# A cross-attention and expert kernel whose first tile's prologue is put in another order, with key emptying moved from VectorE to ScalarE

### What is the reference?

```python
def attention(queries, keys, values):            # 2 x 2048 tokens, 77 context rows, 16 heads of 32
    q = (queries @ Wq.T + bq).reshape(B, L, H, E)
    k = (keys @ Wk.T + bk).reshape(B, S, H, E)
    v = (values @ Wv.T + bv).reshape(B, S, H, E)
    attn = softmax(einsum('blhe,bshe->bhls', q, k) * scale)
    return einsum('bhls,bshe->blhe', attn, v).reshape(B, L, H * E) @ Wo.T + bo

def ffn(h):                                      # 2048 experts, 4 heads, 64 keys a side, top 8
    sim = einsum('btphn,hkpn->pbthk', (h @ Wq).reshape(b, t, 2, H, 64), keys)
    sc, ix = top_k(sim, 8)
    scores, pk = top_k(all 64 sums of a head, 8)
    w = silu(einsum('btd,bthkd->bthk', h, down_embed[idx])) * softmax(scores)
    return silu(h @ Wg + bg) * (h @ Wu + bu) @ Wd + bd + einsum('bthk,bthkd->btd', w, up_embed[idx])

x = x + attention(layernorm(x), ctx, ctx)
x = x + ffn(layernorm(x))
```

### Which lines change?

In the first tile the rows of x have a semaphore each, and each row's statistics and root are taken on their own. The flips (transposes) of the first norm use four banks (6, 7, 4, 5) and come ahead of the query weights' split; those of the second norm use banks 4, 5, 0, 1. The key product of the first context comes behind the second query group instead of the second flip, and both contexts' keys are emptied from the banks by ScalarE instead of VectorE. The four similarities stand among the second norm's rows and wait for their own row; output and similarity products wait for their weights piece by piece. Of the nine steps of the first row's retrieval four stay in the prologue, and five go beside the first blocks. The column biases have a semaphore of their own and are loaded earlier.

```diff
+RETRIEVED = 4
 def attention_pieces(i):
-    out += [("stats", i, 0, t) for t in range(TT)]
-    out += [("root", i, 0, 0, TT)] + [("centre", i, 0, t) for t in range(TT)] + [("wq", i, 0), ("wq", i, 1)]
-    out += [("flip", i, 0, t) for t in range(TT)]
-    out.append(("pause", i))
+    if i == 0:
+        for t in range(TT):
+            out += [("stats", i, 0, t), ("root", i, 0, t, t + 1)]
+            if t:
+                out.append(("centre", i, 0, t - 1))
+        out.append(("centre", i, 0, TT - 1))
+        out += [("flip", i, 0, t) for t in range(TT)] + [("wq", i, 0), ("wq", i, 1)]
+    else:
...
     if i == 0:
-        for t in range(TT):
-            out.append(("out", i, t))
-            if t:
-                out.append(("centre", i, 1, t - 1))
-            out.append(("root", i, 1, t, t + 1))
-        out += [("flip", i, 1, 0), ("centre", i, 1, TT - 1), ("flip", i, 1, 1), ("w2", i, 0), ("flip", i, 1, 2), ("w2", i, 1),
-                ("flip", i, 1, 3), ("w2", i, 2), ("w2", i, 3)]
+        out += [("out", i, 0), ("root", i, 1, 0, 1), ("out", i, 1), ("centre", i, 1, 0), ("root", i, 1, 1, 2),
+                ("out", i, 2), ("centre", i, 1, 1), ("root", i, 1, 2, 3), ("centre", i, 1, 2), ("out", i, 3),
+                ("flip", i, 1, 0), ("w2", i, 0), ("root", i, 1, 3, 4), ("w2", i, 1), ("w2", i, 2), ("w2", i, 3),
+                ("flip", i, 1, 1), ("centre", i, 1, 3), ("flip", i, 1, 2), ("sim", i, 0), ("sim", i, 1),
+                ("flip", i, 1, 3), ("sim", i, 2), ("sim", i, 3)]
+        return out
...
     def background():
-        yield from retrieval(0, 1)
+        yield from retrieval(0, RETRIEVED)
...
+        def flip_bank(i, half, t):
+            return (((6, 7, 4, 5), (4, 5, 0, 1))[half] if i == 0 else (6, 7, 6, 7))[t]
...
-                sp.dma_start(xt[0][:, t, :], x_v[0][:, t, :]).then_inc(x_in[0], 16)
+                sp.dma_start(xt[0][:, t, :], x_v[0][:, t, :]).then_inc(x0_in[t], 16)
...
             def out(i, t):                               # TensorE
-                    pe.wait_ge(plane_low, split_at(i, "wo", KD - 1))
...
                 for k in range(KD):
+                    if t == 0:
+                        pe.wait_ge(plane_low, split_at(i, "wo", k))
...
             def sim(i, t):                               # TensorE
+                if i == 0:
+                    pe.wait_ge(z_low, TT + t + 1)
...
-                    pe.wait_ge(plane_low, split_at(i, "w2", KD - 1))
...
                 for k in range(KD):
+                    if t == 0:
+                        pe.wait_ge(plane_low, split_at(i, "w2", k))
...
                 beside([key])
-                if key == ("flip", 0, 0, 1):
+                if key == ("q", 0, 1):
                     keys_of(0)
...
-            def empty_keys(b_, g):                       # VectorE
-                    last = v.tensor_scalar(kbd[b_][rows, col:col + S], bank[g][rows, 0:S],
-                                           bk_c[g][rows, :], None, ALU.add)
+            def empty_keys(b_, g):                       # ScalarE
+                    last = a.activation(kbd[b_][rows, col:col + S], bank[g][rows, 0:S], ACT.Identity, bias=bk_c[g][rows, :])
...
-                elif key == ("w2", 0, KD - 1):           # VectorE
+                elif key == ("sim", 0, 0):
+                    retrieve(0, 0, 0)
+                elif key == ("flip", 0, 1, TT - 1):
                     prepared()
                     split_first(0)
                     split_first(1)
-                elif key == ("sim", 0, 0):
-                    for j in range(len(RET_COST)):
+                    for j in range(1, RETRIEVED):
                         retrieve(0, 0, j)
```

More of the change, by code:

```diff
@@ L52, in attention_pieces @@
         out += [("keys", i), ("vals", i)]
-    out += [("stats", i, 0, t) for t in range(TT)]
-    out += [("root", i, 0, 0, TT)] + [("centre", i, 0, t) for t in range(TT)] + [("wq", i, 0), ("wq", i, 1)]
-    out += [("flip", i, 0, t) for t in range(TT)]
-    out.append(("pause", i))
+    if i == 0:
[6 more added lines that the diff above has]
+    else:
+        out += [("stats", i, 0, t) for t in range(TT)]
+        out += [("root", i, 0, 0, TT)] + [("centre", i, 0, t) for t in range(TT)] + [("wq", i, 0), ("wq", i, 1)]
+        out += [("flip", i, 0, t) for t in range(TT)]
+        out.append(("pause", i))
     out += [("q", i, g) for g in range(KD)]
@@ L76, in attention_pieces @@
     if i == 0:
-        for t in range(TT):
-            out.append(("out", i, t))
-            if t:
-                out.append(("centre", i, 1, t - 1))
-            out.append(("root", i, 1, t, t + 1))
-        out += [("flip", i, 1, 0), ("centre", i, 1, TT - 1), ("flip", i, 1, 1), ("w2", i, 0), ("flip", i, 1, 2), ("w2", i, 1),
-                ("flip", i, 1, 3), ("w2", i, 2), ("w2", i, 3)]
-    else:
-        out += [("out", i, t) for t in range(TT)]
-        out += [("root", i, 1, 0, TT), ("w2", i, 0), ("centre", i, 1, 0), ("centre", i, 1, 1), ("w2", i, 1),
+        out += [("out", i, 0), ("root", i, 1, 0, 1), ("out", i, 1), ("centre", i, 1, 0), ("root", i, 1, 1, 2),
[4 more added lines that the diff above has]
+        return out
+    out += [("out", i, t) for t in range(TT)]
+    out += [("root", i, 1, 0, TT), ("w2", i, 0), ("centre", i, 1, 0), ("centre", i, 1, 1), ("w2", i, 1),
                 ("centre", i, 1, 2), ("flip", i, 1, 0), ("centre", i, 1, 3), ("flip", i, 1, 1), ("w2", i, 2),
@@ L97, in interleave, with retrieval @@
 def interleave():
-    log, attended, ready = [], set(), set()
-    waiting = [("scatter", 0, 0, k) for k in range(HT)]
+    log, attended, ready, waiting = [], set(), set(), []
     state = {"tile": 0, "spent": 0.0}
-    def retrieval(i, t0=0):
-        for t in range(t0, TT):
+    def retrieval(i, done=0):
+        for t in range(TT):
             for j, cost in enumerate(RET_COST):
+                if t == 0 and j < done:
+                    continue
                 log.append(("retrieve", i, t, j))
@@ L225, in program @@
         stage2_in = [sem(f"stage2_in{i}") for i in range(STAGES)]
+        x0_in, bias_in = [sem(f"x0_in{t}") for t in range(TT)], sem("bias_in")
         x_in, out_out = [sem(f"x_in{i}") for i in range(3)], [sem(f"out_out{i}") for i in range(3)]
@@ L309, in roots_at @@
         def roots_at(i, half, t):
-            return 1 + half * (t + 1) if i == 0 else 1 + TT + 2 * (i - 1) + half + 1
+            return half * TT + t + 1 if i == 0 else 2 * TT + 2 * (i - 1) + half + 1
         planes = []
@@ L337, in program @@
         pe_at = {name: n + 1 for n, name in enumerate(pe_groups)}
[L338 to L341, removed]
+        dve_groups = [("v", b_) for b_ in range(B)] + [("w2", 1), ("w2", 3)]
         dve_at = {name: n + 1 for n, name in enumerate(dve_groups)}
-        act_groups = [("w2", 0), ("w2", 2)]
+        act_groups = [("k", b_, g) for b_ in range(B) for g in range(KD)] + [("w2", 0), ("w2", 2)]
         act_at = {name: n + 1 for n, name in enumerate(act_groups)}
@@ L353, in program @@
         N_PIECES = len(pieces) * 16
-        N_CONST = 4 * 16
+        N_CONST = 3 * 16
         PREPARED = 13
+        def flip_bank(i, half, t):
+            return (((6, 7, 4, 5), (4, 5, 0, 1))[half] if i == 0 else (6, 7, 6, 7))[t]
         def turn_bank(i, c):
@@ L370, in sync_program @@
             for t in range(TT):
-                sp.dma_start(xt[0][:, t, :], x_v[0][:, t, :]).then_inc(x_in[0], 16)
+                sp.dma_start(xt[0][:, t, :], x_v[0][:, t, :]).then_inc(x0_in[t], 16)
             sp.dma_start(plane_of(0, "wq")[:, :, :], wqT).then_inc(plane_in[plane_no(0, "wq")], 16)
+            sp.dma_start(bias_col[:, :], columns).then_inc(bias_in, 16)
             sp.dma_start(cT[:, :, :, :], ctxT).then_inc(ctx_in_sb, 16)
             sp.dma_start(wraw["k"][:, :, :], wkT).then_inc(mat_in["k"], 16)
-            sp.dma_start(bias_col[:, :], columns).then_inc(consts_in, 16)
             for dst, src in ((bv_row, abv), (bo_row, abo), (bd_row, bd)):
@@ L491, in sync_program @@
             prepare(1)
-            sp.wait_ge(pre_dve, dve_at["k", 1, KD - 1])
+            sp.wait_ge(pre_act, act_at["k", 1, KD - 1])
             sp.dma_start(kv_dram[:, 0:NS], kbd[1][:, :]).then_inc(kv_out, 16)
@@ L537, in keys_of @@
                     if b_:
-                        pe.wait_ge(pre_dve, dve_at["k", b_ - 1, g])
+                        pe.wait_ge(pre_act, act_at["k", b_ - 1, g])
                     for k in range(KD):
@@ L555, in fold @@
                 for k in range(KD):
-                    pe.wait_ge(pre_dve, dve_at["k", 1, k])
+                    pe.wait_ge(pre_act, act_at["k", 1, k])
                     for q_ in range(KD):
@@ L562, in flip_rows @@
             def flip_rows(i, half, t):
-                b = 6 + t % 2
+                b = flip_bank(i, half, t)
                 pe.wait_ge(centred, (i * 2 + half) * TT + t + 1)
-                if t > 1:
+                if i == 0:
+                    if half and t > 1:
```

(64 more changed lines are left out.)

### What did one profiled run look like?

How to read it: one execution, slowest core, us unless ns; L and a number is a source line. 1 busy time by engine, 2 the same in 40 slices (tenths; PEclk the granted TensorE clock), 3 DMA queues, 4 the chain that set the end, 5 groups by cost and what they waited for, 6 DMA issues and landing times.

```text
span 2438.1 us, 30342 instructions
## 1 busy us (share of the span) xinstructions
PE 2305.0 (95%) x10216; PEld 1854.6 (76%) x10216; DVE 1739.9 (71%) x3819; ACT 1080.1 (44%) x1600; POOL 1218.0 (50%) x1105
## 2 busy tenths in 40 slices
PE   6679899999999999999999999999999999999999
PEld 4557778777877778777787778878788777877877
DVE  6697757976599665987469676796658966597334
ACT  2334434454344544454344454444544444354333
POOL 2047841777147731676317763177613774157620
PEclk9889999999999999999999999999999999999999
DMA  3534336653476434885258762697437963278933
GB/s 126 214 100 78 71 100 194 122 82 75 125 193 122 79 77 142 184 147 80 59 175 163 106 83 70 202 131 100 79 108 193 130 77 73 83 126 128 94 117 104
DMA packets 160360, 287.08 MB, mean 118 GB/s; under 512 B 49230, under 2 KB 49230, under 8 KB 156750
## 3 DMA queue, kind: packets, MB, share of 16 engines
q1 hardware_dynamic: 127438, 284.56, 54.5%
q0 software_dynamic: 32768, 0.59, 1.0%
HBM read 239.71 MB, written 45.00 MB: 117 GB/s over the span
## 4 chain that ended last, share of the span: by engine, by line
PE 50%; DVE 25%; POOL 11%; issue 9%; ACT 3%; DMA 1%; ACTq 0%; SPq 0%; DVEq 0%; POOLq 0%
PE bank L365 16%; PE bank L367 16%; PE bank L366 16%; POOL routing L1250 11%; PE bank L362 2%; DVE first0L L970 2%; DVE den L822 2%; DVE first1L L970 1%; DVE mx L811 1%; DVE seen L931 1%; DVE gate L989 1%; DVE share L927 1%; DVE same L917 1%; DVE second1L L976 1%; DVE index L868 1%
## 5 line engine op out<-in xcount | busy, mean ns | idle before, releaser
L1250 POOL DMA_INDIRECT routing<-share,place x1024 | 1118.4, 1092 | 749.4 <-issue 368.9
L365 PE MATMUL bank<-zT,first0H 128*128 128x512 f32 x768 | 308.8, 402 | 28.1 <-DVE first0L L970 16.3
L365 PE MATMUL bank<-zT,first1H 128*128 128x512 f32 x768 | 309.7, 403 | 16.0 <-DVE gate L984 10.8
L366 PE MATMUL bank<-zT,first1H 128*128 128x512 f32 x768 | 304.3, 396 | 0.0
L367 PE MATMUL bank<-zT,first1L 128*128 128x512 f32 x768 | 304.2, 396 | 0.0
L367 PE MATMUL bank<-zT,first0L 128*128 128x512 f32 x768 | 303.8, 396 | 0.0
L366 PE MATMUL bank<-zT,first0H 128*128 128x512 f32 x768 | 303.6, 395 | 0.0
L1174 ACT ACTIVATE hid0H<-gate 128x512 fp32r<-128x512 f32 x128 | 80.8, 631 | 407.3 <-PE bank L367 229.7
L1174 ACT ACTIVATE hid1H<-gate 128x512 fp32r<-128x512 f32 x128 | 80.9, 632 | 361.0 <-PE bank L367 181.8
L1242 POOL TENSOR_TENSOR xt<-xt,bd_row 128x512 f32<-128x512 f32 x32 | 49.4, 1546 | 362.3 <-DVE zn L756 351.1
L365 PE MATMUL bank<-second0H,hid0H 128*128 128x512 f32 x512 | 203.3, 397 | 0.0
(11 more groups left out here) (160 smaller groups left out, 4848.6 us busy)
## 6 DMA issues: line engine op xcount, KB each, us to landing
stage<-in_mlp SPq DMA_DIRECT2D x128, 512.0 KB, 8.2
stage<-in_experts SPq DMA_DIRECT2D x256, 256.0 KB, 3.3
routing<-zero SPq DMA_DIRECT2D x64, 512.0 KB, 4.6
stage<-in_mlp SPq DMA_DIRECT2D x128, 256.0 KB, 7.7
dense<-routing SPq DMA_DIRECT2D x128, 256.0 KB, 3.8
routing<-share,place POOLq DMA_INDIRECT x1024
xt<-in_x SPq DMA_DIRECT2D x32, 256.0 KB, 6.5
plane<-in_wqT SPq DMA_DIRECT2D x8, 1024.0 KB, 7.8
```

The costliest lines, as they stand in the source:

```text
L365: pe.matmul(o, lH, rH, start=start, stop=False)
L366: pe.matmul(o, lH, rL, start=False, stop=False)
L1250: g_.indirect_dma_start(out=table[i], out_offset=bass.IndirectOffsetOnAxis(ap=place[i % 2][:, t, k:k + 1], axis=0), in_=share[i % 2][:, t, ...
```

### What were the times without the change?

| what | us |
|---|---|
| time, median of 3 runs (2441.91 to 2444.87) | 2444.42 |
| the profiled execution's own time | 2439.4 |
| its span | 2438.1 |
| TensorE (PE) busy | 2305.0 (95%) |
| VectorE (DVE) busy | 1739.9 (71%) |
| ScalarE (ACT) busy | 1080.1 (44%) |
| GpSimd (POOL) busy | 1218.0 (50%) |

### What was predicted before the run?

VectorE, nearly full from 140 us, often holds TensorE in the first 220 us or so; behind that TensorE bounds the kernel. Front 3, emptying 3, output weights 1 and similarities 4 sum to 11 us, so 2433 us, range 2424 to 2442.

### Did it help?

The kernel now needs 0.7% less time.

| what | before, us | after, us |
|---|---|---|
| time, median of 4 runs | 2444.64 (2441.91 to 2446.94) | 2426.78 (2425.70 to 2430.48) |
| ratio, with its 95% interval | | 0.993 (0.9915 to 0.9945) |
| the profiled execution's own time | 2439.4 | 2430.48 |
| its span | 2438.1 | 2429.2 |
| TensorE busy | 2305.0 | 2305.3 |

The kernel is faster by 17.9 us, with 13 to 21 us inside the interval. In the traces TensorE's busy time is the same, so the gain that they show is idle time of TensorE. The two profiled executions are only 8.9 us apart, because that of before, at 2439.4 us, is faster than all four timed runs of its kernel, and that of after is the slowest of its four: the traces place the gain, and the medians size it.

The account below looks back on a forecast made before the run.

Parts of the forecast that it names:

- the output's waiting: Output product in the prologue: waiting for the output weights piece by piece gives about 1 us.
- the deferred retrieval steps: Five retrieval steps left for the first block keep their VectorE time; no term in the sum of 11 us.
- its end moves with its start: VectorE-bound stretch (19.14 and 19.52 of 20 us busy), where TensorE idles: starting earlier, it ends earlier; no separate term.
- The strongest way to the other side: Deferred steps delay TensorE's first weight remainders and gates; lost overlap with similarities outweighs the gain: 2450 us; slower 0.07.
- The front: Start of the prologue: first query matmul about 17 us instead of 20.7, scores near 33 instead of 36.28: 3 us gained.
- Emptying the keys by ScalarE: Scores: the second sixteen emptying operations, 5 us, leave VectorE while it sets the softmax's pace; counted as 3 us.
- The similarities among the rows: Last residual sum to similarities: split weights and rows start the first near 120 instead of 126.06 us; 4 us at its end.

### Why was the prediction right in direction and too small?

**Main cause.** The changed kernel is 17.9 us faster because TensorE's idle time in the first tile's prologue shrank: in the traces the first block's first matmul came at 128.91 us instead of 139.63, 10.7 us earlier. The two traces end only 8.9 us apart, so they place that much of the gain and no more. The part that the runs show most clearly is the waiting for the split weights piece by piece. With only that undone, in the output product and the first similarity, the kernel took 2436.9 us, a ratio of 0.9959 to before instead of 0.993: about 7 us by the times (the intervals, 0.9944 to 0.9974 and 0.9915 to 0.9945, just touch), and 3.2 + 2.5 = 5.7 us in the traces.

Two terms of the forecast sum were too small: the output's waiting, put at 1 us, and the deferred retrieval steps, put at nothing.

**The first failed step: "waiting for the output weights piece by piece gives about 1".** The output half alone measured 3.2 us. The prediction gave no working for its 1 us. With the whole wait put back, TensorE stood idle 3.31 us ahead of the output product instead of 1.41, which is 1.9 us, and it also lost clock: the first matmuls behind it ran 0.63 us each instead of 0.39, at the 1.2 instead of the 2.4 GHz level (granted clock 0.50 against 1.00 over 3 us), so that the first row of output took 4.35 us instead of 3.06 to its sum. The kernel before has the same 3.31 us of waiting, the same 0.63 us a matmul, and 4.60 us to its sum. The Trainium skill, "TensorE: Matmul & The Clock Gate", Part 1, says that the engine's default state is the throttled one and that activity releases it; by that rule a shorter wait also saves time behind the wait, and the traces agree with these numbers.

**The second failed step: the retrieval steps in the VectorE-bound stretch, of which the prediction said that "its end moves with its start".** It counted no gain for leaving five steps of the first row's retrieval to the first blocks, as VectorE's work stays the same. With all nine steps back in the prologue the time was 2433.58 us (0.995 against 0.993, about 5 us), and from 120 to 230 us TensorE waited 18.7 us for the gates instead of 9.8: what stands in front of the first gate on the full VectorE is paid by TensorE. Against the kernel before, the stretch's end did not move with its start either: the fourth row's last large reduction moved from 200.61 to 197.74 us only, 2.9 us, while the first hidden copy (ScalarE's copy of a block's gated values, which TensorE multiplies next) moved from 153.3 to 139.9. VectorE stayed full and did the blocks' work sooner. The strongest way to the other side, that the deferred steps come between TensorE and its gates and cost more than they give, came out the other way round: in front of the first gate five steps cost more than behind it.

**The front (3 us predicted).** Statistics by row started at 3.51 us instead of 7.44 and the first query matmul at 14.75 instead of 20.7 (17 was forecast), but the scores' first reduction came only 1.4 us earlier in this pair of traces. The last query group waited for a weight copy behind ScalarE's 5.31 us of emptying, and matmuls from 14.75 to 20.0 us took 0.63 us each. In the trace of a kernel with the same front (only the second half of the prologue was the old one) they took 0.39 us from 17.4 us on, and that reduction came 2.6 us earlier than before, near the forecast. With the old front, and VectorE emptying the keys, put back, the kernel took 2433.5 us (ratio 0.995), so that front and emptying together are worth about 5 us by the times, near the forecast 6; the intervals (0.9937 to 0.9963 and 0.9915 to 0.9945) overlap.

**Emptying the keys by ScalarE (3 us predicted).** Not settled. From the first reduction of the scores to the remainder of the values it took 39.2 us before and 39.0 after, so the traces show nothing gained there. With VectorE emptying them again the kernel took 2432.75 us (0.995, its interval 0.9936 to 0.9964), which would make the emptying worth about 5 us; but the trace of that kernel was ahead of the changed one's at every mark, and still 0.5 to 0.7 us ahead of the one trace with ScalarE's emptying in which the matmuls sped up as early.

**The similarities among the rows (4 us predicted, at their end).** From the last residual sum to the first block it took 16.0 us instead of 22.5; 2.5 of the 6.5 are the piecewise wait, 4.1 the new order (20.1 us with the old order put back), and the last sum came 1.1 us later behind the first. The traces thus give 3 us for the order. With the old order and the undeferred row the kernel took 2430.06 us (0.9939): about 2 us, not clear of noise. The forecast first similarity at 120 came at 115.86.

**Sum.** 11 us were forecast, and the interval holds 13 to 21. Undoing one part at a time gives 7 us for the piecewise waits, 5 for front and emptying, 5 for the deferral, and 2 for order and deferral together, each uncertain by some 5 us. They can't be added up: the last two share the deferral, and undoing it alone cost more than undoing it with the order. What happens behind the prologue stays partly open. In the traces of before and after the first hidden copy is 13.4 us apart, the 42nd 16.2, the 54th 9.8, and the ends 8.9. Most of the loss between the 42nd and the 54th belongs to the single execution: the kernel with half of the first tile's scatters left out has the same list there and lost 1.5 us instead of 6.4, with TensorE at the lower clock for a shorter time (granted clock 0.79 and 1.00 from 560 to 568 and 568 to 576 us, against 0.68 and 0.68). Leaving those scatters out took 8.2 us off the first expert block's mark and nothing from the time that can be measured, so halving GpSimd's chain of them is worth nothing here. No run isolated the rest.

### What carries over to other kernels?

Price a wait of TensorE by its length and by the matmuls behind it: look whether they run slower after a long idle time, and add that. Where one engine is full, ask not only how much work it has, but which of it stands in front of what the bounding engine waits for. Check a lead of one mark against the bounding engine's busy time some blocks later before it is called a gain.

### What was unexpected in the hardware's numbers?

- Executions of the same first pieces differ by 1 to 3 us at the scores' first reduction. Part of it is that TensorE's matmuls change from 0.63 to 0.39 us at different moments: at 20.0 us in the changed kernel and at 17.4 us in the one with VectorE's emptying, with query matmuls that start at 14.75 and 14.74. The granted clock reads 1.00 for this stretch all the same, so in the first 20 us of these traces the matmuls' durations tell the clock, and that column (the third number from the end) doesn't. First the changed kernel, all at 0.63 us:

```profile
14.70:20.00 5.30, 5.25 (x12) 4.13 (x13) 0.51 (x1) 0.00 (x0) 3.49 (x3) 1.00 1.04 380
```

Then the one with VectorE's emptying, at 0.63 us up to 17.4 us and at 0.39 behind:

```profile
14.70:17.40 2.70, 2.66 (x6) 2.15 (x7) 0.50 (x1) 0.00 (x0) 1.00 (x1) 1.00 1.05 418
17.40:20.00 2.60, 2.60 (x12) 2.12 (x11) 0.15 (x1) 0.87 (x2) 2.60 (x3) 1.00 1.06 362
```

- Sixteen emptyings of 32x77 took ScalarE 5.31 us and VectorE 4.98 us: moving them frees VectorE, but ScalarE is no faster at it. A weight copy queued behind them held TensorE for 1.46 us, and with VectorE's emptying it waited 0.96 us at the same place, for the remainder of the same weights.
